# Expert layers of a fused block: marks written slots innermost, choice weights from a tangent, second sequence's root and rows placed later

### What does this kernel compute?

```python
def _layernorm(x, axis=-1, eps=1e-05):
    m = jnp.mean(x, axis=axis, keepdims=True)
    v = jnp.var(x, axis=axis, keepdims=True)
    return (x - m) / jnp.sqrt(v + eps)

def _L0_ffn_ref(x, router_w, w_gate, w_up, w_down):     # 8 experts, D_MODEL 128, D_FF 512, TOP_K 2
    xf = x.reshape(-1, D)
    logits = xf @ router_w.T
    scores = jax.nn.softmax(logits, axis=-1)
    topk_scores, topk_ids = jax.lax.top_k(scores, TOP_K)
    topk_scores = topk_scores / topk_scores.sum(-1, keepdims=True)
    cw = (jax.nn.one_hot(topk_ids, N_EXPERTS, dtype=xf.dtype) * topk_scores[..., None]).sum(1)

    def body(acc, inputs):
        wg, wu, wd, w = inputs
        h = jax.nn.silu(xf @ wg) * (xf @ wu)
        acc = acc + w[:, None] * (h @ wd)
        return (acc, None)
    out, _ = jax.lax.scan(body, jnp.zeros_like(xf), (w_gate, w_up, w_down, cw.T))
    return out.reshape(Bx, Tx, D)

x = x + _L0_attn_a_ref(_layernorm(x), ...)
x = x + _L0_ffn_ref(_layernorm(x), ...)
x = x + _L0_attn_b_ref(_layernorm(x), ...)
x = x + _L0_ffn_ref(_layernorm(x), ...)
```

### Which lines change?

The marks are written as [tile, slot], with slots innermost, in place of [slot, tile] through a transposed view, and the constant `slot_no` loses its last axis. The weights of the two choices come from a hyperbolic tangent (1/2 -+ 1/2 tanh(far/2)) taken by ScalarE behind slot 5, in place of an exponential before slot 0 and a reciprocal on VectorE. ScalarE's second square root and the unread silu stand behind the first two weight copies and the first row copy. On VectorE the second half of the statistics is split around the making of the first lists, `scale` and `distances` stand behind the second positions, the normed rows of the second sequence (`late_rows`) behind gates 2 and 3 in place of before gate 0, the other experts behind gate 4 in place of 2, the targets behind 5 in place of 4, the weights behind 6 in place of 5. The first comparison for experts covers 8 slots by 8 ends in place of 39 by 16, and the rest follows later. The unread transposes before the first product are 24 in place of 20. Names of semaphores are left out.

```diff
--- before.py
+++ after.py
@@ -1080,7 +1080,7 @@
     const = {k: alloc("list_" + k, [P, n]) for k, n in (("edges", 3 * NT // 2), ("ones_f", 2 * E + 1), ("parts", 2 * E + 1),
                                                        ("iop", 1), ("spare", SLOTS))}
     const["ios"] = alloc("list_ios", [1, SLOTS])
-    for k, shape in (("slot_no", [P, SLOTS, 8]), ("lane_no", [P, P, 8]), ("tile_no", [P, 2, 8])):
+    for k, shape in (("slot_no", [P, SLOTS]), ("lane_no", [P, P, 8]), ("tile_no", [P, 2, 8])):
         const[k] = alloc("list_" + k, shape, BF16)
     return const
 
@@ -1096,7 +1096,7 @@
     nc.gpsimd.memset(const["parts"][:], 0.0)
     count(const["edges"][:, 0:NT // 2], [[P, NT // 2]], P - 1, 0)
     count(const["edges"][:, NT // 2:], [[P, NT]], 0, 0)
-    count(const["slot_no"][:], [[1, SLOTS], [0, 8]], 0, 0)
+    count(const["slot_no"][:], [[1, SLOTS]], 0, 0)
     count(const["tile_no"][:], [[1, NT]], 1, 0)
     count(const["iop"][:], [[0, 1]], 0, 1)
     count(const["lane_no"][:], [[1, P], [0, 8]], 0, 0)
@@ -1225,10 +1225,11 @@
 
 def mark_places(nc, chain, tmp, marks, place_oh, slot_no, lane_no, tile_no, iop, k, placed):
 
-    shape = [P, marks.shape[4], 8]
-    where, lane, tile = (marks[:, k, :, a].rearrange("p i s -> p s i") for a in (2, 1, 0))
-    chain.link(nc.vector.tensor_tensor(where, slot_no, tmp["slotb"][:, k].unsqueeze(1).to_broadcast(shape), ALU.is_equal))
-    nc.vector.tensor_tensor(tile, where, tile_no.unsqueeze(1).to_broadcast(shape), ALU.mult)
+    shape = [P, 8, marks.shape[4]]
+    where, lane, tile = (marks[:, k, :, a] for a in (2, 1, 0))
+    chain.link(nc.vector.tensor_tensor(where, slot_no.unsqueeze(1).to_broadcast(shape),
+                                       tmp["slotb"][:, k].unsqueeze(2).to_broadcast(shape), ALU.is_equal))
+    nc.vector.tensor_tensor(tile, where, tile_no.unsqueeze(2).to_broadcast(shape), ALU.mult)
     nc.vector.tensor_scalar(lane, where, iop, None, ALU.mult)
     nc.vector.tensor_tensor(place_oh[:, k], lane_no, tmp["placeb"][:, k].unsqueeze(1).to_broadcast([P, P, 8]), ALU.is_equal)\
       .then_inc(placed, 1)
@@ -1259,22 +1260,31 @@
 
     E, SLOTS = Router.E, Router.SLOTS
     sover = lists["sover"]
-    chain.link(nc.vector.tensor_tensor(sover[:, :, 0:2 * E], lists["ios"][:].unsqueeze(2).to_broadcast([1, SLOTS, 2 * E]),
-                                       lists["ends"][0:1, 1:].unsqueeze(1).to_broadcast([1, SLOTS, 2 * E]), ALU.is_ge))
+    chain.link(nc.vector.tensor_tensor(sover[:, 0:early, 0:E], lists["ios"][:, 0:early].unsqueeze(2).to_broadcast([1, early, E]),
+                                       lists["ends"][0:1, 1:1 + E].unsqueeze(1).to_broadcast([1, early, E]), ALU.is_ge))
     chain.link(nc.vector.reduce_sum(sef[:, 0:early], sover[:, 0:early, 0:E], AX.X))
     nc.vector.tensor_scalar(lists["etab"][:, 0:early], sef[:, 0:early], float(E - 1), None, ALU.min).then_inc(etab_ready, 1)
 
 
+def whole_tiles_behind(nc, lists, early):
+
+    E, SLOTS = Router.E, Router.SLOTS
+    nc.vector.tensor_tensor(lists["sover"][:, early:, 0:2 * E],
+                            lists["ios"][:, early:].unsqueeze(2).to_broadcast([1, SLOTS - early, 2 * E]),
+                            lists["ends"][0:1, 1:].unsqueeze(1).to_broadcast([1, SLOTS - early, 2 * E]), ALU.is_ge)
+
+
 def other_experts(nc, chain, lists, sef, early, etab_ready):
 
     E, SLOTS = Router.E, Router.SLOTS
     sover = lists["sover"]
-    chain.link(nc.vector.tensor_tensor(sover[:, :, 2 * E:], lists["ios"][:].unsqueeze(2).to_broadcast([1, SLOTS, E]),
-                                       lists["late_ends"][0:1, 1:].unsqueeze(1).to_broadcast([1, SLOTS, E]), ALU.is_ge))
-    chain.link(nc.vector.reduce_sum(sef[:], sover[:], AX.X))
+    chain.link(nc.vector.tensor_tensor(sover[:, early:, 2 * E:],
+                                       lists["ios"][:, early:].unsqueeze(2).to_broadcast([1, SLOTS - early, E]),
+                                       lists["late_ends"][0:1, 1:].unsqueeze(1).to_broadcast([1, SLOTS - early, E]), ALU.is_ge))
+    chain.link(nc.vector.reduce_sum(sef[:, early:], sover[:, early:], AX.X))
     for k in (E - 1, 2 * E - 1):
-        chain.link(nc.vector.scalar_tensor_tensor(out=sef[:], in0=sover[:, :, k], scalar=-float(E), in1=sef[:], op0=ALU.mult,
-                                                  op1=ALU.add))
+        chain.link(nc.vector.scalar_tensor_tensor(out=sef[:, early:], in0=sover[:, early:, k], scalar=-float(E), in1=sef[:, early:],
+                                                  op0=ALU.mult, op1=ALU.add))
     nc.vector.tensor_scalar(lists["etab"][:, early:], sef[:, early:], float(E - 1), None, ALU.min).then_inc(etab_ready, 1)
 
 
@@ -1293,6 +1303,7 @@
     EARLY = 8
     FIRST = HT * 2 + E - 1
     SUMS = FIRST + 4
+    WEIGHTS = 5
 
     with ExitStack() as ctx:
         def sb(name, shape, dt=F32):
@@ -1311,7 +1322,7 @@
         slot_no, lane_no, tile_no = const["slot_no"], const["lane_no"], const["tile_no"]
 
         top, OH = route["top"], route["OH"]
-        far, far_exp, far_sum = (sb(k, [P, NT]) for k in ("far", "far_exp", "far_sum"))
+        far, far_turn = (sb(k, [P, NT]) for k in ("far", "far_turn"))
         unread = sb("unread", [P, 2])
         wts = sb("wts", [P, 2, NT]) if follow is None else follow["wts"]
         marks_a, marks_b = sb("marks_a", [P, 2, 8, 3, FIRST], BF16), sb("marks_b", [P, 2, 8, 3, SLOTS], BF16)
...
@@ -1443,7 +1454,7 @@
                     last.then_inc(iv_done, 1)
 
                 products(IVA, place_a, marks_a, 0)
-                for _ in range(20):
+                for _ in range(24):
                     nc.tensor.transpose(GP[:, 1, 0:P], ident[:], ident[:])
                 pe.wait_ge(experts_loaded, loads)
 
@@ -1529,14 +1540,6 @@
                     act.wait_ge(var_ready, 1)
                 deviations(deviations_done, statistics_done)
                 early_rows()
-                if statistics_done < NT:
-                    act.wait_ge(var_ready, 2)
-                    deviations(statistics_done, NT)
-                act.wait_ge(far_ready, 1)
-                nc.scalar.activation(far_exp[:], far[:], ACT.Exp).then_inc(far_exp_ready, 1)
-
-                act.wait_ge(far_exp_ready, 1)
-                nc.scalar.activation(unread[:, 0:1], far_exp[:, 0:1], ACT.Silu)
 
                 def x_copy(s):
                     act.wait_ge(xt_done, s + 1)
@@ -1559,14 +1562,21 @@
                 act.wait_ge(experts_loaded, loads)
                 act.wait_ge(etab_ready, 1)
                 w_copy(0)
+                w_copy(1)
                 x_copy(0)
-                w_copy(1)
+                if statistics_done < NT:
+                    act.wait_ge(var_ready, 2)
+                    deviations(statistics_done, NT)
+                nc.scalar.activation(unread[:, 0:1], sd[:, 0:1], ACT.Silu)
                 for s in range(SLOTS):
                     if s + 1 < SLOTS:
                         x_copy(s + 1)
                     silu(s)
                     if s + 2 < SLOTS:
                         w_copy(s + 2)
+                    if s == WEIGHTS:
+                        act.wait_ge(far_ready, 1)
+                        nc.scalar.activation(far_turn[:], far[:], ACT.Tanh, scale=0.5).then_inc(far_turned, 1)
 
                 def weigh(q):
                     act.wait_ge(gathered[q][1], 16)
@@ -1580,7 +1590,7 @@
                     for q in range(2):
                         weigh(q)
                 else:
-                    nc.scalar.activation(unread[:, 1:2], far_exp[:, 0:1], ACT.Sqrt)
+                    nc.scalar.activation(unread[:, 1:2], sd[:, 0:1], ACT.Sqrt)
                     for c in range(2):
                         act.wait_ge(wo_turned, c + 1)
                         nc.scalar.activation(YTS[:, c * TQ * P:(c + 1) * TQ * P], UP[:, c], ACT.Copy).then_inc(wo_copied, 1)
@@ -1606,18 +1616,19 @@
                     chain.link(nc.vector.tensor_tensor(far[:], top[:, :, 1], top[:, :, 0], ALU.subtract))
                     nc.vector.tensor_tensor(far[:], far[:], rstd[:], ALU.mult).then_inc(far_ready, 1)
 
-                def late_statistics():
-                    for t in range(statistics_done, NT):
+                def late_statistics(lo, hi):
+                    for t in range(max(lo, statistics_done), hi):
                         last = nc.vector.bn_stats(stats[:, t], X[:, t])
-                    chain.link(last)
+                        if t == hi - 1:
+                            chain.link(last)
 
                 def moments(lo, hi):
                     for t in range(lo, hi):
                         last = nc.vector.bn_aggr(mv[:, t], stats[:, t])
                     last.then_inc(var_ready, 1)
 
-                def late_rows():
-                    for t in range(HT, NT):
+                def late_rows(lo, hi):
+                    for t in range(lo, hi):
                         nc.vector.tensor_scalar(XN[:, t], X[:, t], mv[:, t, 0:1], rstd[:, t:t + 1], ALU.subtract, ALU.mult)\
```

(34 more changed lines are left out.)

### What does the profiler show before the change?

The page is one execution under the profiler, slowest core; times in us unless marked ns, Lnnn a source line. Parts: engine busy times, 40 slices in busy tenths (PEclk is TensorE's granted clock), DMA queues, the critical chain, the costliest instruction groups (busy, mean ns, idle before and its releaser), DMA issues. The chain is left out here.

```text
span 1088.1 us, 27397 instructions
## 1 busy us (share of the span) xinstructions
PE 976.1 (90%) x10438; PEld 665.2 (61%) x10438; DVE 786.5 (72%) x1614; ACT 732.9 (67%) x1475; POOL 433.9 (40%) x572
## 2 busy tenths in 40 slices
PE   5889999999999989964899988999999999489994
PEld 3333333333333333553899977787877878479994
DVE  6799999999999997887633545666667676783343
ACT  4657888888888887633466657677786777445663
POOL 3753211222111112222377533555555554047762
PEclk9879999999999999995999989999999999789997
DMA  2243111111111110161013312121213411011132
GB/s 74 88 118 113 36 31 32 35 50 38 31 32 32 32 32 2 34 200 56 24 53 105 102 50 102 40 79 40 80 66 129 156 41 40 20 47 49 52 96 85
DMA packets 42151, 68.68 MB, mean 63 GB/s; under 512 B 10088, under 2 KB 21096, under 8 KB 40104
## 3 DMA queue, kind: packets, MB, share of 16 engines
q1 hardware_dynamic: 34424, 55.12, 15.7%
q0 software_dynamic: 4992, 10.23, 3.4%
q10 hardware_dynamic: 2608, 1.58, 0.5%
HBM read 51.79 MB, written 14.68 MB: 61 GB/s over the span
## 5 line engine op out<-in xcount | busy, mean ns | idle before, releaser
L803 ACT ACTIVATE PB<-S 128x512 f32<-128x512 f32 x576 | 307.9, 597 | 73.3 <-PE S L609 68.5
L916 DVE TENSOR_REDUCE mx<-S 128x2 f32<-128x1024 f32 (+1 forms) x192 | 207.5, 1127 | 6.7 <-PE S L595 6.7
L871 POOL TENSOR_SCALAR_AFFINE_SELECT PB<-PB 128x512 f32<-128x512 f32 x128 | 78.9, 635 | 305.7 <-ACT PB L803 305.7
L644 PE MATMUL PV<-PB,VP 128*32 128x256 f32 (+2 forms) x2432 | 177.7, 379 | 1.0 <-POOL PB L871 1.0
L1661 DVE TENSOR_TENSOR m_hs<-m_gs,m_UP 128x512 f32<-128x512 f32 x78 | 53.6, 687 | 123.0 <-ACT m_gs L1547 120.9
L609 PE MATMUL S<-W 50*128 50x512 bf16 (+3 forms) x768 | 124.3, 329 | 5.0 <-ACT PB L803 4.2
L595 PE MATMUL S<-W 48*128 48x512 bf16 (+3 forms) x640 | 94.5, 326 | 13.3 <-DVE mx L912 4.9
L1410 POOL DMA_INDIRECT yd_rows<-m_ys,m_target x78 | 76.8, 985 | 72.0 <-DVE m_ys L1668 60.7
L1404 POOL DMA_INDIRECT m_xs<-xn_rows,m_source x78 | 76.4, 980 | 59.4 <-DVE m_source L1242 36.3
L644 PEld LDWEIGHTS PV<-PB,VP 128*32 128x32 f32 x2432 | 51.6, 108 | 70.3 <-issue 60.8
L595 PEld LDWEIGHTS S<-W 48*128 48x128 bf16 x640 | 26.8, 94 | 107.4 <-issue 46.7
(11 more groups left out here) (386 smaller groups left out, 1906.7 us busy)
## 6 DMA issues: line engine op xcount, KB each, us to landing
d_LQ<-l_rows SPq DMA_DIRECT2D x15, 1024.0 KB, 4.8
W<-qk_parts SPq DMA_DIRECT2D x210, 32.0 KB
qk_parts<-OT SPq DMA_DIRECT2D x24, 256.0 KB, 3.1
W<-qk_parts SPq DMA_DIRECT2D x30, 96.0 KB
W<-in_L_ffn_w_gate SPq DMA_DIRECT2D x1, 2048.0 KB, 9.3
W<-in_L_ffn_w_up SPq DMA_DIRECT2D x1, 2048.0 KB, 14.3
xn_rows<-m_XN SPq DMA_DIRECT2D x8, 256.0 KB, 2.3
m_GA<-yd_rows SPq DMA_DIRECT2D x8, 256.0 KB, 4.6
```

The costliest lines, as they stand in the source:

```text
L644: ins = nc.tensor.matmul(PV[32 * u:32 * u + 32, shift + col:shift + end], VP[:, g, kb, u // 2, :], PB[:, slot, col:end], start=(kb == 0 an ...
L803: nc.scalar.activation(PB[:, j % NPB, :], S2[:, j % 3, :], ACT.Exp, scale=SC).then_inc(exp_done, 1)
L871: nc.gpsimd.affine_select(out=tri, in_=tri, compare_op=ALU.is_ge, fill=0.0, base=0, pattern=[[0, U], [1, P]], channel_multiplier=-1).then_ ...
L916: nc.vector.reduce_max(mx[:, g % 2, c, :, heads[0], qb], S1[:, b, :, 0:w], AX.X)\
```

### What were the times without the change?

| what | value |
|---|---|
| time, median of 3 runs | 1090.51 us (1089.79 to 1091.44) |
| time of the profiled execution | 1089.87 us |
| its span, first to last instruction | 1088.1 us |
| TensorE (PE) busy | 976.1 us, 90% |
| VectorE (DVE) busy | 786.5 us, 72% |
| ScalarE (ACT) busy | 732.9 us, 67% |
| GpSimd (POOL) busy | 433.9 us, 40% |
| mean granted TensorE clock | 0.962 |

### Faster or slower?

The edit saved 1.6% of the run time.

The kernel after takes 1073.17 us (median of 4 runs, 1071.92 to 1075.14) beside 1090.61 for the kernel before on the same chip: a ratio of 0.9842, 95% interval 0.9825 to 0.9859, 17.4 us by the medians. The profiled execution took 1075.14 us, the longest of the four; its span is 1073.4 us.

The account below looks back on a forecast made before the run. TensorE waiting for VectorE at the start of both expert layers was taken as the bound. Gains of 9.5 us in the first layer and 8 in the second sum to 17.5, giving 1073 us, range 1068 to 1082.

Parts of the forecast that it names:

- A contiguous mark takes 0.35 or 0.5 us: VectorE's marks at each expert layer's start: 184 elements fall from 0.96 to 0.35 us, 312 from 1.53 to 0.5.
- 1.3 us from each of four: Saving per marking, two before the first gather: 2.7 us there, and 2.5 us from each behind gates 0 and 1.
- The first products come 5 us sooner in the first layer and 3 in the second: First multiplication by gate weights in each expert layer: 5 us sooner in the first, 3 us in the second.
- 0.5 us for the smaller expert comparison: Head of the expert layers: the smaller comparison gives 0.5 us more to the first weight copy.
- 4.5 us close in the first layer and 5 in the second: First product to ninth turn: 4.5 us of 4.05 idle plus 2.8 slow clock close; second layer, 5 of 6.5.
- Normed rows written behind gates 2 and 3 take 2 us out of VectorE's lead: Second sequence's rows, moved from before gate 0 to behind gates 2 and 3, take 2 us of VectorE's lead.
- A microsecond gained before the ninth slot is one of the whole: In each expert layer TensorE runs without gaps from the ninth slot, so 1 us saved earlier shortens the whole by 1.
- The way to the other side: the tangent brings two table loads: Slot 5 of each layer: two loads of 1.28 us; with unchanged mark costs and delayed turns 1093 us; slower 0.02.
- Four more unread products: Before the first turn in the expert layers: they delay it, part of the way to 1093 us; slower 0.02.

### Why was the prediction right?

Forecast were 1073 us from 1090.5; measured were 1073.17 (ratio 0.9842, 0.9825 to 0.9859). The main cause is the marks, the tensors from which TensorE makes the lists of rows to gather: VectorE wrote them in bf16 with strides of 138 and 234 bytes, 0.96 us for 184 elements and 1.54 for 312; written contiguously they take 0.35 and 0.47. TensorE waits for these instructions, two sets of them ahead of the first gather and one behind each of the first two gates (VectorE's multiplication of a slot's silu by its up product). With that alone the kernel took 1078.5 us, 12.9 less than before; with that alone put back 1085.7, 12.6 more than after. The rest of the change gives 5.6 us by itself.

- *A contiguous mark takes 0.35 or 0.5 us.* Measured 0.35 and 0.47. The estimate was right, and the reason too: with contiguous writes and the old order of operands a mark of 184 elements took 0.26 us. The prediction's "1.3 us from each of four" fits the two markings of 184 elements only (1.4 measured); its sum rightly goes on with 2.5 for each of the two longer ones (2.6 measured).
- *The first products come 5 us sooner in the first layer and 3 in the second.* Measured 4.86 and 2.82. With the marks alone it was 2.8 in each, so the rest of the change gave 2.1 us here in the first layer and nothing in the second, where the forecast's 0.5 us for the smaller expert comparison did not show. Of the 2.1, the order of ScalarE is a part: with its second root and a table load put back ahead of the weight copies the product came 1.1 us later. The remainder was not taken apart.
- *Of the idle and slow time up to the ninth slot's turn (TensorE's transpose of its gathered rows) 4.5 us close in the first layer and 5 in the second.* Measured 5.62 and 5.02. The first was mis-sized by 1.1 us. With the marks alone it was 3.4 and the first products still ran cold, eight matmuls in 2.04 us; in the kernel after they took 1.13, and the first two slots, which hold the cold matmuls, passed some 2 us faster.
- *Normed rows written behind gates 2 and 3 take 2 us out of VectorE's lead.* They took 2.15 us of it. Put back ahead of gate 0 they cost 2.0 us of the first layer's way to the ninth turn and 0.3 of the second's, 1076.5 us in all.
- *A microsecond gained before the ninth slot is one of the whole.* True inside the layers: from the ninth turn of the second to the end it took 103.25 us before and 103.17 after. It was not true for the first layer's gain. Of 10.5 us there 3.0 were gone at the second layer's start, and the prediction had no term for that. In the decay layer, whose code is the same, TensorE's granted clock (its levels are 2.4 and 1.2 GHz) fell to 0.62 and 0.64 over 4 us each, where before it stood at 1.00; the same 16 matmuls took 3.14 us in place of 2.02. A second profile of the same kernel shows both falls again. Over thirteen traces the first fall costs 1.6 us and the second 1.4: with the marks alone, or with the root ahead of the copies, neither came and the stretch took 399.1 us as before; four kernels had only the second, and the others both. What decides it is not known.
- *The way to the other side: the tangent brings two table loads.* It brings none: one load is left in each layer's head, and no other up to its end. With an exponential in the same place there were two of 1.28 us in each layer and the kernel took 1079.1 us, 6.0 more by medians of two chips, of which the traces explain 3.3.
- *Four more unread products, transposes that only keep TensorE busy, delay the first turn.* In part: in the first layer the 24 held the turn some 0.4 us. On the whole they are no loss: with 20 the kernel took 1076.2 us, and the second layer's first product ran at half clock.

That the total came out within 0.2 us is in part luck. In the profiled executions the span fell by 14.7 us: 18.4 gained in the two layers, 3.0 lost between them, 0.7 by a later start, which varies by 3 us from trace to trace whatever was edited. The forecast sum was 17.5, so the two layers gave 0.9 more than forecast, and the loss that nobody forecast ate more than that. The medians fell by 17.4, because the profiled execution of the kernel after lies 2.0 us above its median and that of the kernel before 0.7 below; where the other executions were faster, stays open. So do the causes of the two falls: filling TensorE's pause ahead of the decay layer with 18 more transposes did not remove them, and that kernel took 4.7 us more.

What is left: the ninth turn still waited 1.06 and 1.20 us for its rows. With its gather issued one slot sooner the wait is gone in both layers and the kernel took 1071.7 us, or 1071.0 with those 18 transposes added, which gave nothing beside it. Both intervals overlap that of the kernel after; the shorter stretches of the traces are the better evidence.

### What carries over to other kernels?

Read which engine the first dependent product waits for, and price its instructions by element and by stride: two-byte elements written with large steps took 2.8 to 3.3 times as long as contiguous ones here, and the fix is a matter of which axis stands innermost. Choose the layout that is contiguous for both writer and reader; where only the writer was helped, TensorE's strided reads and the clock that fell behind them took 7 us back. TensorE's clock can fall at other work after a change than before it: here 10.5 us gained in the first expert layer arrived at the second as 7.5. So compare profiles by stages and not by their totals.

### What did the runs show of the hardware?

- Two sources, strided write, bf16 on VectorE: 0.96 us for 184 elements and 1.54 for 312, so 4.5 ns for each further element; contiguous 0.35 and 0.47, 1.0 ns; contiguous with an inner axis of 8 0.26 and 0.31, under 0.5 ns. With one of the sources strided as well it took the same (0.97 us). The Trainium skill (SBUF — State Buffer, "Door 1: The DMA port swizzle") says that each access that goes to a new line of 16 bytes pays a penalty; the runs agree with that in kind. The Trainium skill (Vector Engine (DVE) Microarchitecture Reference, "Measured stream behaviour on trn2") gives for a 4-byte element 1.71 ns with the destination hopping 4 KiB and 2.50 with it stepping 24 words; 4.5 was measured here for two bytes and steps of 138 and 234 bytes.
- TensorE read bf16 marks with a step of 16 bytes in 3.04 us for 16 matmuls, against 1.14 contiguous, both at a granted clock of 1.00; behind them the clock was at 0.50, and the next eight matmuls took 1.75 us in place of 1.14.
- The same 24 unread transposes took 4.03 us in the second layer of one kernel and 5.36 in that of five others, four of which do not edit that layer's head: when the clock rises is not fixed to the start of the work. It moved the first product by 0.9 us.
- Work whose code is the same ran at a granted clock of 1.00 in one kernel and of 0.62 to 0.64 over 4 us in another, and again in its second profile; ahead of one such fall TensorE was busy for 3.40 of 6 us, and for 3.34 where no fall came.
